# Routing of the second expert layer inside the attention's units, its tokens in two groups of 16 token tiles

**Profiler page.** One profiled execution on the slowest core, in us unless ns is written; L12 is line 12 of the kernel. 1 busy time (PEld: TensorE's weight loads), 2 busy tenths in 40 slices (PEclk: granted clock), 3 DMA queues, 4 the chain that ended last, 5 costly groups with the idle time before them and its releaser, 6 DMA issues. The chain is left out here.

```text
span 1794.4 us, 35338 instructions
## 1 busy us (share of the span) xinstructions
PE 1369.1 (76%) x11889; PEld 759.4 (42%) x11889; DVE 1319.9 (74%) x2573; ACT 979.1 (55%) x2212; POOL 1125.7 (63%) x809
## 2 busy tenths in 40 slices
PE   3658888451989615999999999999999971179891
PEld 2347667351989602222232222322222221168891
DVE  6979999673776755777788877887778876556773
ACT  1369999450767513555555555555555532157671
POOL 5577777347761742777777677677766724577256
PEclk9889999755999856999999999999999985589996
DMA  4325000207888510110011111001111100268783
GB/s 143 88 61 191 0 0 0 98 2 226 274 286 252 169 46 21 24 24 20 20 24 24 24 24 24 22 15 24 24 25 24 24 1 4 78 223 285 233 274 84
DMA packets 102394, 152.87 MB, mean 85 GB/s; under 512 B 25208, under 2 KB 70776, under 8 KB 101752
## 3 DMA queue, kind: packets, MB, share of 16 engines
q1 hardware_dynamic: 77944, 117.95, 22.6%
q0 software_dynamic: 8192, 16.79, 2.9%
q10 hardware_dynamic: 16128, 16.46, 2.6%
HBM read 89.25 MB, written 35.55 MB: 70 GB/s over the span
## 5 line engine op out<-in xcount | busy, mean ns | idle before, releaser
L1643 POOL TENSOR_TENSOR bh_Es<-bh_Es,bh_E 128x1024 f32<-128x1024 f32 x186 | 460.2, 2474 | 69.3 <-ACT bh_E L1849 56.6
L1849 ACT ACTIVATE bh_E<-bh_psS 128x512 f32<-128x512 f32 x512 | 277.7, 594 | 233.7 <-PE bh_psS L1718 233.2
L1742 PE MATMUL bh_psO<-bh_E,bh_V 128*64 128x512 f32 x1024 | 276.9, 620 | 0.0
L1932 DVE TENSOR_REDUCE bh_Mx<-bh_psA 128x1 f32<-128x512 f32 x352 | 233.1, 686 | 26.3 <-PE bh_psA L1697 14.5
L1713 PE MATMUL bh_psS<-bh_QH,bh_KH 128*128 128x512 f16 x512 | 193.8, 389 | 3.8
L1718 PE MATMUL bh_psS<-bh_QL,bh_K 128*128 128x512 f16 x512 | 191.9, 385 | 4.4 <-ACT bh_QL L1840 0.3
L1640 POOL TENSOR_TENSOR bh_Es<-bh_E 128x1024 f32<-128x1024 f32 x31 | 73.0, 2356 | 151.6 <-ACT bh_E L1849 151.6
L1248 POOL DMA_INDIRECT scratch_xs<-f_XS,f_slot x128 | 133.7, 1044 | 38.8 <-issue 38.8
L450 POOL TENSOR_TENSOR a_Qx<-band_Q,band_headm 128x1024 f16<-128x1024 f16 x64 | 121.1, 1892 | 58.9 <-PE a_psS L611 58.9
L485 ACT ACTIVATE a_E<-a_psS,a_nb 128x128 f32<-128x128 f32 x512 | 148.6, 401 | 8.3 <-DVE a_nb L524 8.3
L1926 DVE SCALAR_TENSOR_TENSOR bh_QL<-bh_psA,full_bkq,bh_KH 128x512 f16<-128x512 f32 x64 | 47.9, 748 | 122.8 <-ACT bh_KH L1833 117.9
(11 more groups left out here) (399 smaller groups left out, 4114.3 us busy)
## 6 DMA issues: line engine op xcount, KB each, us to landing
f1m_wbuf<-scratch_wblk SPq DMA_DIRECT2D x53, 514.0 KB
f2m_wbuf<-scratch_wblk SPq DMA_DIRECT2D x53, 514.0 KB
bh_QH<-bh_KH SPq DMA_DIRECT2D x64, 128.0 KB
f1m_xs<-scratch_xs SPq DMA_DIRECT2D x53, 128.0 KB, 4.6
scratch_y<-f1m_ysb ACTq DMA_DIRECT2D x53, 128.0 KB
f2m_xs<-scratch_xs SPq DMA_DIRECT2D x53, 128.0 KB, 4.7
scratch_y<-f2m_ysb ACTq DMA_DIRECT2D x53, 128.0 KB
bh_K<-bh_KH SPq DMA_DIRECT2D x32, 128.0 KB
```

The source lines that it names most:

```text
L1643: engine.tensor_tensor(Es[:], Es[:], E[:, t, :], ALU.add).then_inc(summed, 1)
L1742: ins = nc.tensor.matmul(psO[s][DB * a:DB * (a + 1), :], V[:, s, t, :], E[:, t, a * HALF:(a + 1) * HALF], start=(t == 0), stop=(t == KT - 1))
L1849: nc.scalar.activation(E[:, t, a * HALF:(a + 1) * HALF], score_bank(u, t, a)[:], ACT.Exp, scale=SCALE_B).then_inc(exp_done, 1)
L1932: V_.tensor_reduce(Mx[:, i // 2, i % 2:i % 2 + 1], row_bank(u % 2, i), AX_X, ALU.max).then_inc(max_done, 1)
```

**Timings so far.**

| | before |
|---|---|
| time, median of 3 runs | 1801.78 us (1796.43 to 1804.42) |
| profiled execution, its own time | 1796.2 us |
| its span in the trace | 1794.4 us |
| PE busy in the span | 1369.1 us (76%) |
| DVE / ACT / POOL busy | 1319.9 (74%) / 979.1 (55%) / 1125.7 us (63%) |
| last exponential sums of the heads stage (POOL) end | about 1450 us |
| second mixture, its first instruction | 1555.97 us |
| slot tiles in each mixture | 53 (15 + 23 + 15) |

**Reference program.**

```python
x = x + banded_attention(_layernorm(x), ...)      # 16 heads, window 64
x = x + ffn(_layernorm(x), ...)                   # first expert layer
x = x + full_attention(_layernorm(x), ...)        # 8 heads of 64, with a layernorm of its output
x = x + ffn(_layernorm(x), ...)                   # second expert layer, same weights

def ffn(x, ...):                                  # 8 experts, the best 2 of each token
    xn = (x - mu) * rsqrt(var + eps) * gamma + beta
    probs = softmax(xn @ Wr + br)
    scores, idx = top_k(probs, 2)
    full = [relu(xn @ W1[e] + b1[e]) @ W2[e] + b2[e] for e in experts]     # 128 -> 512 -> 128
    c = einsum('ef,efh->eh', relu(b1), W2) + b2
    output = sum over the two of scores * (full[idx] - c[idx] + sum(c))
    return x + output

def full_attention(x, ...):
    o = softmax(q k^T / 8) v                      # 4 batches x 8 heads, 1024 x 1024 scores each
    y = layernorm(o @ W_out + b_out) * ln_gamma + ln_beta
    return (y + x) / sqrt(2)
```

**Patch.** The second expert layer has no route stage any more. A class `Late` holds its operations; they are issued from within the attention's units (chunks 0 to 5, and the choice and the places for token tiles 0 to 15), and from within the mixture's slot tiles (output projection of chunks 6 and 7 and their routing, and the choice for token tiles 16 to 31). The second layer's tokens are in two groups of 16 token tiles (23 + 23 slot tiles) in place of three of 8, 16 and 8; the first layer keeps its three. The scatters of the first group stand in units 24 to 31, those of the second in the mixture. In the second mixture, `psX` and `psY` have one buffer each in place of two, and a PSUM bank serves the side work. Adding the attention's `b2` to `X` moves from VectorE in the units to GpSimd in the preparation, ahead of the low parts of the weights.

```diff
+class Plan:
+
+
+    def __init__(self, sizes, sets):
+        self.NG = len(sizes)
+        self.GROUPS = tuple((sum(sizes[:g]), n) for g, n in enumerate(sizes))
+        self.GTILES = tuple(n + NE - 1 for n in sizes)
+        self.GBASE = tuple(sum(self.GTILES[:g]) for g in range(self.NG))
+        self.SLOT_TILES = sum(self.GTILES)
+        self.MAXN = max(sizes)
+        self.MAXJ = self.MAXN // 2
+        self.SETS = sets
+
+
+PLAN1 = Plan((8, 16, 8), (1, 4, 4))
+PLAN2 = Plan((16, 16), (1, 4))
...
-GROUPS = ((0, 8), (8, 16), (24, 8))
-SETS = (1, 4, 4)
...
-def mixture(nc, X, W, XS, identh, gate, slot, owner, io, scr, tag, out):
+def mixture(nc, X, W, XS, identh, gate, slot, owner, io, scr, tag, plan, late=None, out=None):
...
+        NB1 = 2 if late is None else 1
...
-        psX = [ps(f"psX{h}", [P, 2, 2, P], F16) for h in range(2)]
+        psX = [ps(f"psX{h}", [P, 2, 2, P], F16) for h in range(NB1)]
         psZ = [[ps(f"psZ{h}{a}", [P, 2, TS]) for a in range(2)] for h in range(2)]
-        psY = [ps(f"psY{h}", [P, 2, D]) for h in range(2)]
+        psY = [ps(f"psY{h}", [P, 2, D]) for h in range(NB1)]
+        bank = None if late is None else ps("bank", [P, CH])
 
...
+                    if late is not None and m in GBASE:
+                        sp.wait_ge(late.placed, GBASE.index(m) + 1)
...
+                else:
+                    for t in LAST_SCATTER:
+                        for c in LAST_CHUNKS:
+                            if t == RSTD_BEFORE[c]:
+                                late.out_rstd(nc, pool, c)
+                            if t == SCALES_BEFORE[c]:
+                                late.scales(nc, pool, c)
+                            if t == ADD_BEFORE[c]:
+                                late.add_normed(nc, pool, X, c)
                         for k in range(2):
+                            late.scatter(nc, pool, t, k)
...
+                def side(m):
+                    for c in LAST_CHUNKS:
+                        at = m - LAST_AT[c]
+                        if at == 1:
+                            late.normalise(nc, act, c)
+                        if at == 3:
+                            late.norm_x(nc, act, X, c)
+                            late.high(nc, act, c)
+                        if at == 5:
+                            late.turn_out(nc, act, bank, c)
+                    for g in LAST_GROUPS:
+                        if m == LAST_CHOICE[g][1]:
+                            late.first_exp(nc, act, g)
+                        if m == LAST_CHOICE[g][2]:
+                            late.second_exp(nc, act, g)
 
                 if W is not None:
...
+                def side(m):
+                    for c in LAST_CHUNKS:
+                        at = m - LAST_AT[c]
+                        if at == -1:
+                            late.out_stats(nc, dve, bank, c)
+                        if at == 1:
+                            late.out_shift(nc, dve, c)
+                        if at == 2:
+                            late.out_add(nc, dve, X, c)
+                            late.stats_of(nc, dve, X, c)
+                        if at == 3:
+                            late.shift_x(nc, dve, c)
+                        if at == 4:
+                            late.low(nc, dve, c)
+                        if at == 7:
+                            late.take_logits(nc, dve, bank, c)
+                    for g in LAST_GROUPS:
+                        for part in range(3):
+                            if m == LAST_CHOICE[g][part]:
+                                late.choose(nc, dve, g, part)
+                        for part in range(3):
+                            if m == LAST_PLACE[g][part]:
+                                late.place(nc, dve, bank, g, part)
+
...
+                def side(m):
+                    for c in LAST_CHUNKS:
+                        at = m - LAST_AT[c]
+                        if at == -1:
+                            for j in range(TPC):
+                                late.output(nc, pe, bank, c, j)
+                        if at == 5:
+                            late.turn(nc, pe, bank, c)
+                        if at == 7:
+                            late.logits(nc, pe, bank, c)
+                    for g in LAST_GROUPS:
+                        if m == LAST_RANKS[g]:
+                            late.ranks(nc, pe, bank, g)
+
...
+LAST_CHUNKS = (NCH - 2, NCH - 1)
+LAST_AT = {NCH - 2: 0, NCH - 1: 3}
+LAST_GROUPS = (1,)
+LAST_CHOICE, LAST_RANKS, LAST_PLACE = {1: (10, 10, 10)}, {1: 11}, {1: (12, 12, 12)}
+OUT_AT = {0: 9, 1: 11, 2: 17, 3: 18, 4: 25, 5: 27}
+CHOOSE_AT = {0: 22}
+PLACE_AT = {0: 23}
+SCATTER_AT = {24 + i: (2 * i, 2 * i + 1) for i in range(8)}
+LAST_SCATTER = tuple(range(16, 32))
+RSTD_BEFORE = {NCH - 2: 16, NCH - 1: 16}
+SCALES_BEFORE = {NCH - 2: 16, NCH - 1: 16}
+ADD_BEFORE = {NCH - 2: 16, NCH - 1: 16}
+
+
+class Late:
...
+    def scales(self, nc, pool, c):
+
+        G = nc.gpsimd
+        pool.wait_ge(self.xstats_ready, c + 1)
+        r1, r2 = self.r1[:, c % 2], self.r2[:, c % 2]
+        if c >= 2:
+            pool.wait_ge(self.xs_lo, c - 1)
+        G.tensor_tensor(self.xvar[:], self.xmv[:, :, 1], self.epsc[:], ALU.add).then_inc(self.r_step, 1)
+        pool.wait_ge(self.r_step, 4 * c + 1)
+        G.tensor_tensor(r1, self.xvar[:], self.halfneg[:], ALU.pow).then_inc(self.r1_ready, 1)
+        pool.wait_ge(self.r1_ready, c + 1)
+        G.tensor_tensor(self.vr[:], self.xmv[:, :, 1], r1, ALU.mult).then_inc(self.r_step, 1)
+        pool.wait_ge(self.r_step, 4 * c + 2)
+        G.tensor_tensor(self.vr[:], self.vr[:], r1, ALU.mult).then_inc(self.r_step, 1)
+        pool.wait_ge(self.r_step, 4 * c + 3)
+        G.tensor_tensor(self.vr[:], self.vr[:], self.epsc[:], ALU.add).then_inc(self.r_step, 1)
+        pool.wait_ge(self.r_step, 4 * c + 4)
+        G.tensor_tensor(r2, self.vr[:], self.halfneg[:], ALU.pow).then_inc(self.r2_ready, 1)
...
+    def add_normed(self, nc, pool, X, c):
+
+        tiles = slice(TPC * c, TPC * (c + 1))
+        pool.wait_ge(self.u_ready, c + 1)
+        nc.gpsimd.tensor_tensor(X[:, tiles, :], X[:, tiles, :], self.u[:], ALU.add).then_inc(self.u_added, 1)
+
...
+    def scatter(self, nc, pool, t, k):
+
+        g = self.group_of(t)
+        pool.wait_ge(self.placed, g + 1)
+        nc.gpsimd.indirect_dma_start(
+            out=self.scr[f"xs{g}"][0:self.plan.GTILES[g] * 2 * P, :], out_offset=bass.IndirectOffsetOnAxis(ap=self.slot[:, k, t:t + 1], axis=0),
+            in_=self.XS[:, t].rearrange("p a d -> p (a d)"), in_offset=None).then_inc(self.scattered[g], 16)
...
+def attention_and_experts(nc, X, io, scr, out, plan):
+
+    with Stage(nc, "late") as st:
+        late = Late(st, plan, scr)
+        with Stage(nc, "full") as inner:
+            sb = inner.sb
+            wTh, wTl = sb("wTh", [P, T], F16), sb("wTl", [P, T], F16)
+            wkq = sb("wkqh", [P, HB, P], F16), sb("wkql", [P, HB, P], F16)
+            wv = sb("wvh", [P, HB, DB], F16), sb("wvl", [P, HB, DB], F16)
+            consts = late.identh, sb("bkq", [P, HB])
+            out_consts = late.bob, sb("gb", [P, D]), sb("bb", [P, D])
+            consts_loaded = inner.sem("consts_loaded")
+            full_prepare(nc, X, wTh, wTl, wkq, wv, (late.woh, late.wol), consts, out_consts, consts_loaded, late, io, scr)
+            full_heads(nc, X, wTh, wTl, wkq, wv, consts, consts_loaded, late)
+        mixture(nc, X, None, late.XS, late.identh, late.gate, late.slot, late.owner, io, scr, "f2m", plan, late, out)
 
 
...
+                pool.wait_ge(b2_set, 2)
+                for c in range(NCH):
+                    tiles = slice(TPC * c, TPC * (c + 1))
+                    pool.wait_ge(added, c + 1)
+                    nc.gpsimd.tensor_tensor(X[:, tiles, :], X[:, tiles, :], b2[:, None, :].broadcast_to([P, TPC, D]),
+                                            ALU.add).then_inc(x_shifted, 1)
+                pool.wait_ge(x_shifted, NCH)
...
-                            output(c, t - 4)
+                        for c in chunks(u, 0):
+                            late.output(nc, pe, bank, c, t - 4)
+                        if t == 4:
+                            for c in chunks(u, 3):
+                                late.turn(nc, pe, bank, c)
+                        if t == 6:
+                            for g in groups(PLACE_AT, u):
+                                late.ranks(nc, pe, bank, g)
+                        if t == 7:
+                            for c in chunks(u, 4):
+                                late.logits(nc, pe, bank, c)
...
+                    for g in groups(PLACE_AT, u):
+                        late.first_exp(nc, act, g)
+                        late.second_exp(nc, act, g)
                     exp(u, 4)
-                    if phase == 1:
-                        normalise(c)
+                    for c in chunks(u, 1):
+                        late.normalise(nc, act, c)
                     exp(u, 5)
```

(100 more changed lines are left out.)

475 lines of the change are left out of this document (340 added, 135 removed).

**After the run.** Slower: a run takes 1.3% more time than it did.

| | before | after |
|---|---|---|
| time, median | 1799.82 us (1796.43 to 1804.42) | 1819.99 us (1814.1 to 1827.73) |
| ratio, 95% interval | | 1.0127 (1.0102 to 1.0152) |
| profiled execution, its own time; its span | 1796.2; 1794.4 us | 1827.73; 1825.9 us |
| slot tiles of the second mixture | 53 | 46 |

The kernel got 1.27% slower. The profiled execution of after is the slowest of its four, so its trace shows 31.5 us more where the medians show 20.2 us. Of that, 5.8 us are there already when the attention's preparation begins (650.95 against 656.74 us), in code that the change leaves alone.

A forecast was written before the change was run, and what follows sets the result against it. The prediction held that barriers, not an engine, bound the kernel where the change acts. A side sum of -70 us, with +20, +15 and +5 for the attention, gave -30, so 1771 us, between 1740 and 1802.

The forecast's parts named there:

- Its rival: Late attention units: scatters and side chains stop every engine in turn, 100 us instead of 52, about 1820 us; slower had 0.11.
- routing and first scatters no longer stages of their own: Between last attention unit and first slot tile: 76 us and 22 us fall out, about 8 us of loading stays, -90.
- seven slot tiles fewer: Second mixture: seven slot tiles at 3.12 us each no longer run, -22 us.
- old pauses in the mixture: Second mixture: the pauses for the later groups' scatters, about 10 us, go away, -10.
- scatters in the units: Late attention units: four scatters ahead of six adds delay GpSimd's last sum about 3 us in seven units, +20.
- all other side work in the units: Attention units: transposes, logits, statistics and the choice on busy engines add about +15 us.
- shift of `X` in the preparation: Attention's preparation: the shift of `X` done there adds +5 us.
- side work in line with the slot tiles: Mixture: chunks 6 and 7 and the second group's choice and places, chains of small VectorE steps, +12 us.
- pause for the second group's scatters: Mixture: 32 scatters, 43 us, start only at slot tile 12; loading waits from tile 22 on, +15 us.
- weighing of 16 token tiles: Beside the mixture: GpSimd weighs 16 token tiles in place of 8, +5 us.
- longer end: After the last slot tile: 32 gathers in place of 16, so the last 41 us grow by 20.
- the price list: Attention units: charges of +20 us for scatters delaying GpSimd's last sum, about +15 for transposes, logits, statistics and choice.

**Why the prediction was wrong.**

It forecast 1771 us (1740 to 1802) and a kernel faster by 1.6%; measured were 1819.99 us, slower by 1.27%. Its rival said 1820 us: the side work stops the late units' engines in turn and costs, with its parts in the preparation and the mixture, 100 us in place of 52. That the time agrees is in part luck. Those parts measured 78 us (48.6, 10.8 and 18.6); the rest came from a longer pause and smaller savings, and the rival put the weight on the scatters and the late units, while units 12 to 21 lost the most.

All terms, by the two traces (us):

| term | forecast | measured |
|---|---|---|
| routing and first scatters no longer stages of their own | -90 | -80.4 |
| seven slot tiles fewer | -22 | -21.4 |
| old pauses in the mixture | -10 | -4.5 |
| scatters in the units | +20 | +3.6 |
| all other side work in the units | +15 | +45.0 |
| shift of `X` in the preparation | +5 | +10.8 |
| start of the heads stage | none | +2.7 |
| side work in line with the slot tiles | +12 | +18.6 |
| pause for the second group's scatters | +15 | +28.4 |
| weighing of 16 token tiles | +5 | +8.4 |
| longer end | +20 | +14.6 |
| sum | -30 | +25.8 |

The stages ahead of the attention's preparation, which the change leaves alone, add 5.8 us to the traces' difference of 31.5. The split of the units' 48.6 us goes by the one run with the scatters moved out.

**The main cause.** The stage that the change removes gave its time back (80.4 us from late in the attention to the first slot tile, 21.4 us for seven slot tiles), but the work put inside the attention's units cost 48.6 us over 30 units, and most of that is one small step: four VectorE operations of 128x128 that form the low halves of a chunk, with two SBUF operands, stood ahead of the row maxima while GpSimd added 1024-element rows in SBUF. They took 4.4 to 5.4 us in place of 1.13, and TensorE, ScalarE and GpSimd waited behind them. With only these moved behind the row maxima of the unit before, the kernel took 1788.92 us, 31 us less, 0.9947 of before (0.9929 to 0.9965): this alone turns the change from 1.3% slower to 0.5% faster. With four spare operations ahead of the row maxima the kernel took 1799.19 us when their operand lay in PSUM and 1822.34 us when it lay in SBUF (one run each), so it is the meeting with GpSimd in SBUF that costs: 19.4 us in four units, where such operations with the operand in PSUM cost 6.7. By the Trainium skill ("SBUF — State Buffer", "Who interferes with whom"), a VectorE instruction with two SBUF inputs contends with a GpSimd instruction that reads SBUF, and the pair of ports is locked for a whole instruction. The traces agree: 1.13 us with one such input, 5.67 us with two, ending as GpSimd's adds end.

Two things make 4.4 us cost 7 us of a unit. The operations stand ahead of what TensorE needs. And the granted clock falls during TensorE's wait of 4.6 us, so that it runs at half the clock for a while behind it (granted clock 0.50, four matmuls in 1.97 us in place of 1.08). In the four units that such operations stretched most the granted clock was 0.89 to 0.90 and TensorE busy for 100.3 us; with the operations moved it was 1.00 and 90.5 us.

**The step that failed in the units: the price list.** The prediction charged 20 us for scatters that delay GpSimd's last sum, and about 15 us for all the rest. Moving the scatters out of the units gave back 3.6 us net (about 6 us, less 2.6 in a unit whose low halves then met the adds). Before the change GpSimd idles 3.9 to 4.7 us ahead of the first add of each of the last units, and the 5 us of scatters can use that up; that it is this idle time which takes them in is the reading, and only their small cost is shown. Judging GpSimd's room from the end of a unit was the error. The rest cost about 45 us, 32 of them the place of the low halves. VectorE's operations were priced by how long they run alone, not by what runs beside them nor by what stands behind them in its order. The two errors, 16 us too much and 30 too little, partly cancel, which is luck.

**The second cause: the pause in the mixture.** The prediction had the second group's scatters hold up the loads by 15 us; it was 28.4 us (31.4 us between two slot tiles in place of 3.05). The length of the chain of scatters (43.8 us for 32) and its start (1630 us, at slot tile 12 of the first group's 23) were as forecast. What it had to cover them was not. Eight slot tiles were still done, not ten, because SyncE, which issues in order, stood in the wait for the scatters and held back the weights of slot tile 22 as well (22 weight loads and 23 row loads had been issued by then); and from the last scatter's end to TensorE's next matmul another 6.1 us went by, to the next slot tile's copy 11.9. With half of the scatters left out (those of each token's second choice) the kernel took 1796.30 us, 23.7 us less and level with before (0.9978 to 1.0003), and the pause was 4.5 us. So the loss has two causes, and either of them taken away undoes it; the low halves are the larger, by 31 against 23.7 us.

**The preparation.** Predicted +5, measured +10.8 us. With the shift of `X` back on VectorE in the units it was 33.1 us again, the units took 2.4 us more, and the kernel 1813.66 us (1.0050 to 1.0105 of before).

**The other terms.** Of the removed stretches' 90 us, 80.4 came: the weights of six slot tiles are issued ahead of the first rows, 12 us that the scatters had hidden, so the mixture's first row transposes start 16.5 us after its first instruction, not 8. Of the old pauses only 4.5 us of one wait were there to win; the 7 us around the first group's weighing stayed, and grew to 15.3.

The weighing is the same meeting in another form. VectorE's operations beside GpSimd's four 128x2048 ones, after the change (timelines of VectorE, then of GpSimd):

```profile
1741.31 0.69 DVE L1358 TENSOR_TENSOR f2m_Hl<-f2m_R,f2m_Hh 128x512 f16<-128x512 f32 x1
1742.84 2.91 DVE L1356 CAST f2m_Hh<-f2m_R 128x512 f16<-128x512 f32 x1 [0.84 <-ACT f2m_R L1297]
1745.79 3.98 DVE L1358 TENSOR_TENSOR f2m_Hl<-f2m_R,f2m_Hh 128x512 f16<-128x512 f32 x1
1749.69 4.72 DVE L1356 CAST f2m_Hh<-f2m_R 128x512 f16<-128x512 f32 x1
1754.44 4.86 DVE L1358 TENSOR_TENSOR f2m_Hl<-f2m_R,f2m_Hh 128x512 f16<-128x512 f32 x1
```

```profile
1741.61 7.60 POOL L1241 TENSOR_TENSOR f2m_got<-f2m_got,late_gate 128x2048 f32<-128x2048 f32 x2 [4.02 <-DMA f2m_got<-scratch_y,late_slot]
1749.29 9.46 POOL L1245 TENSOR_TENSOR X<-X,f2m_got 128x2048 f32<-128x2048 f32 x2
```

The first ends with one of GpSimd's; each of the other three lasts about as long as one. The casts have a single SBUF input and are held up all the same, so two inputs are not the only way into this. This was read from the trace and no run took it away. Open are also 2.7 us at the start of the heads stage, and what is left of the units' growth with the low halves moved (16.6 us over 30 units). 4.8 of it is in unit 24, and not by its scatters: without them it was as long. There VectorE's steps for the places take 7.4 us ahead of the reciprocal for which TensorE waits 3.6 us; no run moved them.

**What to carry to other kernels.**

When work is moved from a stage of its own into a busy loop, price each operation by what runs beside it and by what waits behind it in its engine's order: 1.1 us of VectorE work on SBUF beside long GpSimd operations became 4.4 to 5.4, and 7 of the unit, because the busiest engine waited and then ran at half its clock for a while. Put such operations behind the ones that feed the busiest engine, or give them an operand in PSUM. And a scatter chain that starts late in a pipeline needs as many tiles of loaded work in front of its readers as it lasts.

**What was not expected of the hardware.**

- GpSimd's issue of an indirect DMA (0.96 us and 0.30 to the next) did not hold up VectorE's operations with two SBUF operands: four took 1.13 us beside it (unit 28), and 5.38 us in the same unit when the scatters were moved away and GpSimd's adds stood there.
- A blocked VectorE operation is shown as busy, not as idle: the four casts and subtractions above stand with 2.9 to 4.9 us each where 0.4 and 0.7 us are their own, and VectorE's busy total (1320.0 against 1319.9 us before) doesn't show it. The idle time appears on other engines.
- Row maxima, which read PSUM, kept their 0.69 us each beside the same GpSimd adds.
